# Two graph-attention layers on one core: where layer 2's edge codes come from, and the shape of three small products

**Profiler page.** How to read it: one execution, slowest core, us unless ns; L and a number is a source line. 1 busy time by engine, 2 the same in 40 slices (tenths; PEclk the granted TensorE clock), 3 DMA queues, 4 the chain that set the end, 5 groups by cost and what they waited for, 6 DMA issues and landing times.

```text
span 578.9 us, 15888 instructions
## 1 busy us (share of the span) xinstructions
PE 536.7 (93%) x6474; PEld 483.6 (84%) x6474; DVE 509.5 (88%) x910; ACT 451.6 (78%) x617; POOL 22.3 (4%) x20
## 2 busy tenths in 40 slices
PE   5969999999999999999736989999999999999994
PEld 5648888888888888888725989989999999989994
DVE  4699999899999999996889989989798979999793
ACT  0669996868685959591469999899899989999860
POOL 2200001010101010101000000000000000000000
PEclk9999999999999999999965999999999999999998
DMA  8979599989898989884029115737185455701000
GB/s 277 320 273 292 170 346 386 332 322 339 316 344 311 348 308 354 303 324 164 4 74 371 68 55 186 270 135 226 47 287 224 147 184 177 262 3 38 2 21 20
DMA packets 64528, 124.90 MB, mean 216 GB/s; under 512 B 5912, under 2 KB 13784, under 8 KB 64472
## 3 DMA queue, kind: packets, MB, share of 16 engines
q1 hardware_dynamic: 59736, 121.75, 60.2%
q10 hardware_dynamic: 4736, 2.36, 1.5%
HBM read 111.48 MB, written 12.62 MB: 214 GB/s over the span
## 4 chain that ended last, share of the span: by engine, by line
PE 72%; ACT 10%; DVE 9%; issue 2%; DVEq 0%
PE banks L474 40%; PE banks L445 31%; ACT sign L302 9%; PE banks L439 1%; DVE xy L802 1%; DVE mask L422 1%; PE banks L824 1%; DVE mask L426 1%; DVE acc L794 1%; DVE edge L351 1%; DVE tb L794 0%; DVE vals L1395 0%; DVE featT L390 0%; ACT tb L521 0%; ACT xy L816 0%
## 5 line engine op out<-in xcount | busy, mean ns | idle before, releaser
L445 PE MATMUL banks<-xy,mask 128*128 128x130 f16 x4096 | 252.2, 221 | 3.6 <-DVE mask L426 3.1
L445 PEld LDWEIGHTS banks<-xy,mask 128*128 128x128 fp8e4 x4096 | 238.9, 97 | 9.8 <-DVE mask L426 3.7
L474 PE MATMUL banks<-xy,mask 128*128 128x258 f16 x2048 | 231.5, 274 | 5.1 <-DVE mask L369 4.3
L302 ACT ACTIVATE sign<-edge,nfc 128x1024 int8<-128x1024 f32 x221 | 231.8, 1137 | 0.6 <-DMA edge<-f_rows 0.6
L474 PEld LDWEIGHTS banks<-xy,mask 128*128 128x128 fp8e4 x2048 | 199.6, 98 | 36.2 <-issue 5.9
L271 ACT ACTIVATE sign<-f1bc,nfc 128x512 int8 (+1 forms) x256 | 160.6, 718 | 1.1 <-DVE flag L731 1.1
L351 DVE TENSOR_SCALAR edge<-raw 128x2048 uint8<-128x2048 int32 x64 | 77.8, 1219 | 0.0
L503 ACT ACTIVATE tb<-banks,uvcur 128x258 f32<-128x258 f32 x32 | 15.2, 474 | 57.6 <-PE banks L474 57.6
L361 DVE SCALAR_TENSOR_TENSOR mask<-edge,sign 128x512 int32<-128x512 int32 x64 | 43.4, 678 | 1.9 <-ACT sign L271 0.8
L369 DVE SCALAR_TENSOR_TENSOR mask<-edge,mask 128x512 int32<-128x512 int32 x64 | 43.6, 682 | 0.1
L422 DVE SCALAR_TENSOR_TENSOR mask<-f1bc,sign 128x1024 int32<-128x1024 int32 x32 | 39.0, 1219 | 3.4 <-ACT sign L302 3.4
(11 more groups left out here) (140 smaller groups left out, 311.6 us busy)
## 6 DMA issues: line engine op xcount, KB each, us to landing
raw<-in_adjT SPq DMA_DIRECT2D x88, 1024.0 KB, 6.3
codes<-edge SPq DMA_DIRECT2D x40, 256.0 KB, 6.7
f1bc<-codes SPq DMA_DIRECT2D x10, 512.0 KB, 4.9
featT<-codes SPq DMA_DIRECT2D x10, 512.0 KB, 4.6
edge<-f_rows SPq DMA_DIRECT2D x8, 512.0 KB, 6.6
x<-in_x ACTq DMA_DIRECT2D x4, 512.0 KB, 10.8
featT<-in_inlayer2T SPq DMA_DIRECT2D x4, 512.0 KB, 7.8
result<-x SPq DMA_DIRECT2D x3, 512.0 KB, 7.3
```

The lines of the kernel that those rows point to most:

```text
L302: last = nc.scalar.activation(pieces(sign1(g), p // 2, g)[:, j], f1row[:, hh, :].rearrange("p (f i) -> p f i", f=2), ACT.Sign, bias=nfc[:, ...
L445: mm = nc.tensor.matmul(bank[k][:, 130 * kind:130 * kind + 130], mask1(g, kind)[:, c], v[:, G * g + j, hh, kind, :, :], start=False, stop= ...
L474: mm = nc.tensor.matmul(sums(L, k, 0)[kind], mask_of(L, g, kind, 0)[:, c], v[:, t, 0, kind, :, :], start=begin, stop=end)
```

**Starting point.**

| | before |
|---|---|
| median of three | 580.86 us |
| profiled execution, its own time / its span | 580.63 / 578.9 us |
| TensorE, VectorE, ScalarE busy | 93%, 88%, 78% |
| chain of waits: mask products, layer 1 (L474) / layer 2 (L445) | 40% / 31% |
| conversion for layer 2 (L390), one | 1.21 us, 24 of them |
| a sign piece on ScalarE (L302) / on VectorE (L407) | 1.14 / 0.74 us |

**Reference program.**

```python
h = relu(layernorm(x));  h2 = inlayer2 @ W.T + b
x = x + softmax(leaky_relu(f1[:, None] + f2[None, :], 0.01) masked by adj > 0) @ h     # layer 1
h = relu(layernorm(x));  V = h @ W3.T + b3                        # two heads of 64
e = leaky_relu(s1[:, None] + s2[None, :], 0.2) masked by adj == 1 # s1, s2 for each head
x = x + softmax(e) @ V                                            # layer 2, for each head
```

**Modification.** All 64 code tiles are stored in layer 1 and read back in layer 2; the loads and conversions of int32 in layer 2 are gone. VectorE takes one sign piece of four in seven groups of every pass but the first (`ALL`); in passes 1 to 6 it took one in four groups. The seed product reads 128 partitions instead of one. Eight products of constants into a bank that isn't read run ahead of the f1/f2 products, and those write 128 columns (64 times the same two) instead of 2, of which the first two stay.

```diff
-FRESH = (1, 3, 5, 7)
-EDGES_AT = ((2, 3, 5, 6), (0, 2, 3, 5))
-SIGNS_OF = {0: (1, 3, 5, 7), 1: (1, 2, 5, 7), 2: (2, 3, 5, 7), ..., 7: (1, 2, 3, 4, 5, 6, 7)}
+ALL = (1, 2, 3, 4, 5, 6, 7)
+SIGNS_OF = {0: (1, 3, 5, 7), **{p: ALL for p in range(1, 2 * NW)}}
+WARM = 8
...
-        def kept(b, g):
-            return b == 0 or g not in FRESH
         def edge_count(b, g):
-            return sum(kept(c, f) for c in range(b + 1) for f in range(NG) if f % RAW == g % RAW and (c < b or f <= g))
+            return 2 * b + g // RAW + 1
-        def load_wide(sp, b, m):
...
-        def vector_edge1(dve, b, m):
...
                 if g == 0:
-                    nc.tensor.matmul(bank[k][:, 0:130], tiny[0:1, :], vmean[0:1, hh, :, :], start=True, stop=False,
+                    nc.tensor.matmul(bank[k][:, 0:130], tiny[:, :], vmean[:, hh, :, :], start=True, stop=False,
                                      skip_group_check=True)
...
-                with sp.Fori(3, NB) as b:
+                with sp.Fori(1, NB) as b:
                     for g in range(NG):
                         load_unit(sp, L0, b, g, False)
-                        if kept(1, g):
-                            store_edges(sp, b - 1 if g < RAW else b, (g - RAW) % NG)
+                        store_edges(sp, b - 1 if g < RAW else b, (g - RAW) % NG)
...
-                    for m, g in enumerate(g for g in range(NG) if kept(b, g)):
+                    for g in range(NG):
                         sp.wait_ge(L1["mask_ready"], NG * (2 * b - 1) + g + 1)
                         load_edges(sp, b, g)
-                        load_wide(sp, b, RAW + m)
-                    rows_of(b, 1)
-                    if b + 1 < NW:
-                        for m in range(RAW):
-                            load_wide(sp, b + 1, m)
+                        if g == NG - 2:
+                            rows_of(b, 1)
...
                         if g + 1 in SIGNS_OF[p]:
                             vector_sign1(p, g + 1)
-                        if hh == 1 and b + 1 < NW and g in EDGES_AT[0]:
-                            vector_edge1(dve, b + 1, EDGES_AT[0].index(g))
-                        if hh == 0 and g in EDGES_AT[1]:
-                            vector_edge1(dve, b, len(EDGES_AT[0]) + EDGES_AT[1].index(g))
...
             pe.wait_ge(pv_ready, 1)
+            for _ in range(WARM):
+                nc.tensor.matmul(bank[7][:, :].rearrange("p (n c) -> p n c", c=P), tiny[:, :],
+                                 tiny[:, :].unsqueeze(1).broadcast_to([P, 4, P]), start=True, stop=True)
             for t in range(T):
...
-                mm = nc.tensor.matmul(bank[2][:, 2 * t:2 * t + 2], featT[:, t * P:(t + 1) * P], pv[:, 0:2],
-                                      start=True, stop=True)
+                mm = nc.tensor.matmul(bank[2][:, 2 * t:2 * t + P].rearrange("p (n c) -> p n c", c=2), featT[:, t * P:(t + 1) * P],
+                                      pv[:, 0:2].unsqueeze(1).broadcast_to([P, P // 2, 2]), start=True, stop=True)
```

More of the change, by code:

```diff
@@ L36 @@
 STEPS_AT = ((1, 1.5, 2, 2.5, 3, 4, 4.5, 5, 5.5, 6.5, 7), (0, 0.5, 1, 1.5, 2.5, 4))
-FRESH = (1, 3, 5, 7)
-EDGES_AT = ((2, 3, 5, 6), (0, 2, 3, 5))
-SIGNS_OF = {0: (1, 3, 5, 7), 1: (1, 2, 5, 7), 2: (2, 3, 5, 7), 3: (1, 2, 5, 7), 4: (2, 3, 5, 7), 5: (1, 2, 5, 7), 6: (2, 3, 5, 7), 7: (1, 2, 3, 4, 5, 6, 7)}
+ALL = (1, 2, 3, 4, 5, 6, 7)
+SIGNS_OF = {0: (1, 3, 5, 7), **{p: ALL for p in range(1, 2 * NW)}}
 LAG = 2
@@ L241, in load_edges @@
                          codes.rearrange("(b g) p i -> p b g i", g=NG)[:, 2 * b:2 * b + 2, g, :]).then_inc(edge_in[g % RAW], 16)
-        def kept(b, g):
-            return b == 0 or g not in FRESH
         def edge_count(b, g):
-            return sum(kept(c, f) for c in range(b + 1) for f in range(NG) if f % RAW == g % RAW and (c < b or f <= g))
-        def fresh_index(b, m):
-            return 2 * len(FRESH) * (b - 1) + m
-        def load_wide(sp, b, m):
[L256 to L261, removed]
+            return 2 * b + g // RAW + 1
         def scalar_signs(act, b, g, first, begin, end):
@@ L285, in scalar_unit, with pieces @@
                 scalar_signs(act, b, g, first, 0, G)
-        def pieces(tile, b, g):
-            return tile.rearrange("p (f j i) -> p j f i", f=2, j=G) if kept(b, g) else tile.rearrange("p (j f i) -> p j f i", f=2, j=G)
+        def pieces(tile):
+            return tile.rearrange("p (f j i) -> p j f i", f=2, j=G)
         def taken_by(p):
@@ L301, in scalar_signs1 @@
             for j in range(begin, min(end, count)):
-                last = nc.scalar.activation(pieces(sign1(g), p // 2, g)[:, j], f1row[:, hh, :].rearrange("p (f i) -> p f i", f=2),
+                last = nc.scalar.activation(pieces(sign1(g))[:, j], f1row[:, hh, :].rearrange("p (f i) -> p f i", f=2),
                                             ACT.Sign, bias=nfc[:, G * g + j, 2 + hh:3 + hh], scale=-1.0)
@@ L406, in vector_sign1 @@
             hh = p % 2
-            nc.vector.tensor_scalar(pieces(sign1(g), p // 2, g)[:, G - 1], f1row[:, hh, :].rearrange("p (f i) -> p f i", f=2),
+            nc.vector.tensor_scalar(pieces(sign1(g))[:, G - 1], f1row[:, hh, :].rearrange("p (f i) -> p f i", f=2),
                                     nfc[:, G * g + G - 1, 2 + hh:3 + hh], ONE8, ALU.is_ge, ALU.mult).then_inc(L1["t_ready"], 1)
@@ L414, in vector_unit1 @@
             dve.wait_ge(L1["s_ready"], NG * p + g + 1)
[L415 to L419, removed]
+            dve.wait_ge(edge_in[g % RAW], 16 * edge_count(p // 2, g))
             if g in SIGNS_OF[p]:
@@ L438, in tensor_unit1 @@
                 if g == 0:
-                    nc.tensor.matmul(bank[k][:, 0:130], tiny[0:1, :], vmean[0:1, hh, :, :], start=True, stop=False,
+                    nc.tensor.matmul(bank[k][:, 0:130], tiny[:, :], vmean[:, hh, :, :], start=True, stop=False,
                                      skip_group_check=True)
                 for j in range(G):
-                    at = (k // 4) * G * IB + j * IB + (k % 4) * P if kept(p // 2, g) else j * WB + k * P
+                    at = (k // 4) * G * IB + j * IB + (k % 4) * P
                     c = slice(at, at + P)
@@ L665, in pool_rstd, with run_core @@
             nc.gpsimd.tensor_tensor(rstd[:, at:at + tiles], vare[:, at:at + tiles], mhalf[:, at:at + tiles], ALU.pow).then_inc(L["rstd_done"], 1)
-        def run_core(eng, first, unit, before, after, at, rest=lambda: None, end={}, tail=lambda: None, loops=((1, NB),)):
+        def run_core(eng, first, unit, before, after, at, rest=lambda: None, end={}, tail=lambda: None):
             first()
             rest()
[L673 to L681, removed]
+            with eng.Fori(1, NB) as b:
+                for step in before:
+                    step(b - 1)
+                for g in range(NG):
+                    unit(b, g)
+                    for m in range(len(at)):
+                        if at[m] == g:
+                            after[m](b - 1)
             tail()
@@ L997, in loads0 @@
                     store_edges(sp, 0, g - RAW)
-                for b in (1, 2):
+                with sp.Fori(1, NB) as b:
                     for g in range(NG):
                         load_unit(sp, L0, b, g, False)
[L1001 to L1004, removed]
-                with sp.Fori(3, NB) as b:
-                    for g in range(NG):
-                        load_unit(sp, L0, b, g, False)
-                        if kept(1, g):
-                            store_edges(sp, b - 1 if g < RAW else b, (g - RAW) % NG)
+                        store_edges(sp, b - 1 if g < RAW else b, (g - RAW) % NG)
                 for g in range(RAW, NG):
-                    if kept(1, g):
-                        sp.wait_ge(L0["edge_done"], NB * NG - NG + g + 1)
-                        store_edges(sp, NB - 1, g)
+                    sp.wait_ge(L0["edge_done"], NB * NG - NG + g + 1)
+                    store_edges(sp, NB - 1, g)
             rows = f1_rows.rearrange("(h t) p -> h (t p)", h=2)
@@ L1023, in factored0 @@
                 for r in range(RING):
-                    sp.wait_ge(stored[r], 16 * (2 * NB if kept(1, r) else RING))
+                    sp.wait_ge(stored[r], 16 * 2 * NB)
                 sp.wait_ge(L0["s_ready"], NB * NG)
@@ L1053, in factored1 @@
                     load_edges(sp, 0, g)
-                for m in range(RAW):
-                    load_wide(sp, 1, m)
                 for b in range(1, NW):
                     rows_of(b, 0)
-                    for m, g in enumerate(g for g in range(NG) if kept(b, g)):
+                    for g in range(NG):
                         sp.wait_ge(L1["mask_ready"], NG * (2 * b - 1) + g + 1)
                         load_edges(sp, b, g)
-                        load_wide(sp, b, RAW + m)
-                    rows_of(b, 1)
-                    if b + 1 < NW:
-                        for m in range(RAW):
-                            load_wide(sp, b + 1, m)
+                        if g == NG - 2:
```

(18 more changed lines are left out.)

**After the run.** The kernel now needs 1.6% less time.

| | before | after |
|---|---|---|
| median | 580.84 us | 571.39 us (570.89 to 572.61) |
| ratio | | 0.9836 (0.9817 to 0.9856) |
| profiled execution, its own time / its span | 580.63 / 578.9 us | 571.7 / 569.8 us |
| TensorE, VectorE, ScalarE busy | 93%, 88%, 78% | 91%, 87%, 76% |
| first to last piece in which TensorE runs blocks 1 to 7 of layer 1 | 77.58 + 200.33 us | 77.12 + 200.33 us |

The changed kernel is 9.5 us faster, clear of the spread of single executions (572.61 at most against 580.77 at least before); 16.4 us were forecast. The two spans differ by 9.1 us: 0.5 us ahead of block 1 of layer 1, nothing in blocks 1 to 7, 8.9 us behind them, less 0.2 us in the tail.

What follows compares the result with a forecast made beforehand. The prediction took TensorE to set the pace in layer 2 and to stay busy in layer 1; 580.9 - 14 - 3.5 + 1 = 564.4 us, with 560 to 572 us for eight in ten.

Steps and rivals of the forecast that it cites:

- A seed costs 0.26 us on one partition and will cost 0.06 on 128: Layer 2, TensorE: a seed product on 128 partitions was estimated to cost what any other product costs, 0.20 us less.
- seven passes give 11.2 us for the seeds: Layer 2: with TensorE setting the pace, cheaper seeds save 1.6 us a pass, 11.2 us over seven passes.
- waits at the turn: Layer 2, between passes: the 0.5 us of a 32.3 us pass that products and seeds, 31.8 us, leave unexplained.
- most of the waits at the turn, 3 us: Layer 2: fewer conversions on VectorE and sign pieces on ScalarE remove most waits between passes, 3 us over seven passes.
- 1 us of stalls: Layer 1: an allowance of 1 us added for 24 more stores of 256 KB, as all blocks now just fit.
- limit at 349 GB/s: Layer 1, slower case, chance 0.05: stores at this rate add 9 us in six blocks, 589 us if nothing is gained elsewhere.
- The start gives 3.5 us: Start: an earlier high clock saves 1.8 us in two f1 chunks and 1.9 us in column products, together 3.5 us.
- -14, -3.5 and +1 us: The forecast's three terms: layer 2 passes gain 14 us, the start gains 3.5 us, layer 1 stalls cost 1 us.

**Why the prediction was right on the side and too high on the gain.**

The main cause of the measured 9.5 us is layer 2, where a pass fell from 32.3 to 31.0 us, 8.9 us in all between the two traces. It took two parts of the change together: the cheaper seeds count only where VectorE has no conversions left (the loads that fed them went too). The last six passes of layer 2, from the last product of pass 1 to the last product of pass 7, show it without the start. Each row is one trace:

| what the kernel has of the change | last six passes | median of its times |
|---|---|---|
| nothing | 193.56 us | 581.0 us |
| seeds on 128 partitions alone | 192.98 us | 580.8 us |
| all but these seeds | 189.64 us | 575.4 us |
| all but the moved sign pieces | 187.37 us | 571.6 us |
| all | 186.11 us | 571.4 us |

In two more kernels, which differ from the changed one in the start alone, these passes took 186.1 us too. On their own the cheap seeds are worth 0.6 us there, and 3.5 us with the codes stored and the signs moved. With the cheap seeds in place, the conversions and their loads are worth 5.6 us and the moved signs 1.3 us. Another 1.4 us fell between layer 1's last block and these passes; together that is the 8.9 us. The rest comes from the start, which the last three rows share. The measured 571.4 us lies inside the forecast range of 560 to 572 us, at its slow end.

- *A seed costs 0.26 us on one partition and will cost 0.06 on 128.* Right: groups of one seed and eight products fell from 0.724 to 0.52 us. The Trainium skill, "TensorEngine Tiling (Array Packing)", section "Key Properties", says that changing the tiling mode drains TensorE. A price of 0.26 us against 0.06 would fit such a drain, but no record here shows that the mode changes, so this stays an explanation that was not tested.
- *In layer 2 TensorE sets the pace, so seven passes give 11.2 us for the seeds.* This is the step that failed. TensorE set the pace in every other pass only. The chain of waits of the kernel before says so for the pass from 442.30 to 475.08 us, which the forecast passed over, and TensorE's timeline has its one wait there:

```profile
442.90 11.44 ACT sign L302 x11
...
454.38 0.91 DVE featT L390
...
456.48 18.61 PE banks L445 x320
```

```profile
452.47 3.86 PE L445 MATMUL banks<-xy,mask 128*128 128x130 f16 x64 [0.72 <-DVE mask L426]
```

The 0.5 us a pass that the forecast called waits at the turn were 1.0 us in every other pass, behind eleven sign pieces of ScalarE and a conversion of VectorE (L390), and the wait came 10 us after the turn. With the seeds alone, TensorE's waits for masks rose from 2.2 to 8.8 us in four and a bit passes and ate nearly the whole gain; the passes with no conversion in their chain, where TensorE had set the pace at 31.8 us, then lasted 31.75 us on ScalarE's chain. TensorE's own floor is 520 products of 0.058 us, 30.2 us; before, it was 31.8 with a pass of 32.3, and an engine at 0.985 of its pace says nothing on how close the second chain is.
- *The lighter VectorE and ScalarE take away most of the waits at the turn, 3 us.* Wrong in sign: the old wait of 0.7 us in every other pass went, and a new one of 0.9 us at every turn came. From the last bank of a pass to the second mask of group 1, ScalarE and VectorE need 5.0 us. With old seeds TensorE spent 8 x 0.724 = 5.8 us on group 0 and hid it (with the seeds put back it never waited); with new ones it spends 4.2 us. The two terms were priced apart, and the first made the second. Where one VectorE step of 0.61 us was moved out of this chain, a pass got only 0.15 us shorter, since the second group's masks waited next.
- *24 more stores, 98% of the DMA engines, 1 us of stalls.* There were none: 200.33 us for blocks 1 to 7 in both traces, with DMA at 364 GB/s for 116 us on end. The fear of a limit at 349 GB/s, from 328 over its busy share, was unfounded: a share of 0.94 wasn't proportional to what was moved. (The forecast's sum for that case, 580.9 + 9, comes to 590 us and not 589.)
- *The start gives 3.5 us.* Nearly: with the start put back the kernel took 574.1 us, 2.7 us more. Lined up at the moment when the inputs have landed, the new start is 3.3 us shorter on average. Part was given back: TensorE stood still for 2.7 us behind the first f1 products and fell to the low clock (granted 0.50), and with products of constants in that gap the kernel took 570.0 us.

So the forecast terms of -14, -3.5 and +1 us measured -8.9, -0.5 and 0 us in the pair of traces, with 0.2 us more in the tail; the -0.5 would have been about -2 with inputs that landed at the same moment. What stays open is the 0.5 us a pass between 31.75 us (seeds alone, passes with no conversion in the chain) and 31.2 us (no conversions at all): VectorE's order of work, or some effect of the int32 loads other than a wait. No run kept the loads and left out the conversions.

**What to carry to other kernels.**

Before a saving on the busiest engine is multiplied by its count, look in the chain of waits for a second chain that ends as late. Where there is one, a cut on one alone may be worth nothing, and a cut on both more than the sum of the single tries (here 0.6 us for the seeds alone, 3.9 for the rest alone and 7.4 for both, over six passes). When a stage gets shorter, price again what it used to hide. And compare stretches of two traces from the same event (here, inputs landed), since the moment of that event differs between executions by more than the effect.

**What the runs showed of the hardware.**

- One product whose operands lie on one partition, among products on 128, costs 0.26 us where one on 128 partitions costs 0.058, though its own record is as short (225 against 218 ns).
- Reads of 1 MB and writes of 256 KB together kept 364 GB/s for 116 us with no wait on TensorE; with half as many writes it was 328.
- In the kernel before, the granted clock is written as 1.00 from 0 to 42 us, but four f1 products at 21.7 us took 3.76 us and four at 26.5 us took 1.98. The pace of equal products tells the level, 1.2 or 2.4 GHz; the record doesn't in this stretch. The Trainium skill, "TensorE: Matmul & The Clock Gate", section "Seeing it yourself", warns that such events in a trace have been unreliable, and this case agrees.
- After 2.6 to 2.9 us without a product, four f1 products took 2.51 to 3.78 us in four traces (3.78 in that of the changed kernel, at a granted clock of 0.50), and 1.98 us where products of constants filled that gap.
